# Two of four pairs of input rows loaded through ScalarE's DMA queue

**Profiler page.** How to read it: one execution, slowest core, us unless ns; L and a number is a source line. 1 busy time by engine, 2 the same in 40 slices (tenths; PEclk the granted TensorE clock), 3 DMA queues, 4 the chain that set the end, 5 groups by cost and what they waited for, 6 DMA issues and landing times.

```text
span 521.3 us, 8001 instructions
## 1 busy us (share of the span) xinstructions
PE 480.8 (92%) x2384; PEld 286.8 (55%) x2384; DVE 325.3 (62%) x574; ACT 230.9 (44%) x355; POOL 207.5 (40%) x152
## 2 busy tenths in 40 slices
PE   6574977889999999999999999999999999999995
PEld 4331646645666666655555555555555555555553
DVE  1768483755444468577786766656566666666664
ACT  1296653644555554533345433334333433343431
POOL 1006575557633332345334332333232433243423
PEclk9798795699999999999999999999999999999999
DMA  2391002002222220653444343333433334333310
GB/s 60 73 179 28 1 1 61 0 2 44 75 75 73 73 74 31 154 141 90 93 108 113 82 106 85 97 79 98 92 103 97 96 82 97 83 92 92 93 49 9
DMA packets 51393, 40.16 MB, mean 77 GB/s; under 512 B 30991, under 2 KB 50347, under 8 KB 51371
## 3 DMA queue, kind: packets, MB, share of 16 engines
q1 hardware_dynamic: 50791, 39.81, 32.5%
q10 hardware_dynamic: 580, 0.07, 0.1%
HBM read 30.31 MB, written 3.42 MB: 65 GB/s over the span
## 4 chain that ended last, share of the span: by engine, by line
PE 78%; POOL 6%; DVE 5%; ACT 4%; SPq 3%; DMA 2%; issue 1%; POOLq 0%; DVEq 0%
PE ps L925 20%; PE ps L935 18%; PE ps L926 16%; PE ps L810 7%; PE ps L821 6%; PE ps L943 2%; POOL band_a L404 2%; ACT th L509 2%; SPq L225 2%; PE ps L762 1%; POOL ln_sq L394 1%; POOL ln_c L391 1%; POOL ln_s L409 1%; SPq L227 1%; DMA xk<-in_x 1%
## 5 line engine op out<-in xcount | busy, mean ns | idle before, releaser
L642 ACT ACTIVATE sil<-ps 128x496 f32<-128x496 f32 x192 | 112.2, 585 | 180.7 <-PE ps L926 180.6
L1295 DVE TENSOR_TENSOR prod<-sil,ps 128x496 f32<-128x496 f32 x192 | 128.6, 671 | 96.9 <-ACT sil L642 91.5
L455 POOL TENSOR_TENSOR acc<-acc,res 128x496 f32<-128x496 f32 x72 | 92.4, 1284 | 168.8 <-DVE res L1305 168.8
L925 PE MATMUL ps<-x,w_hi 128*128 (+1 forms) x384 | 158.5, 413 | 1.0 <-DVE prod L1295 1.0
L926 PE MATMUL ps<-x,w_lo 128*128 (+1 forms) x384 | 148.8, 388 | 0.0
L925 PEld LDWEIGHTS ps<-x,w_hi 128*128 128x128 f32 x384 | 72.1, 188 | 76.9 <-DVE prod L1295 59.3
L935 PE MATMUL ps<-prod,w_s 128*64 128x496 f32 x384 | 101.0, 605 | 0.4 <-DVE prod L1295 0.4
L926 PEld LDWEIGHTS ps<-x,w_lo 128*128 128x128 f32 x384 | 72.3, 188 | 10.6
L580 ACT ACTIVATE att<-ps 108x744 f32<-108x744 f32 (+1 forms) x56 | 43.4, 790 | 49.1 <-PE ps L810 49.1
L1305 DVE TENSOR_TENSOR res<-ps,db 128x496 f32<-128x496 f32 x84 | 56.0, 667 | 1.4 <-PE ps L935 1.4
L821 PE MATMUL ps<-att,xs 108*64 108x372 f32 (+1 forms) x224 | 46.1, 499 | 0.9 <-DVE o_t L1141 0.5
(11 more groups left out here) (136 smaller groups left out, 455.1 us busy)
## 6 DMA issues: line engine op xcount, KB each, us to landing
db<-dt_d SPq DMA_DIRECT2D x96, 248.0 KB, 4.1
xs<-xn_all SPq DMA_DIRECT2D x16, 189.0 KB
x<-x_s SPq DMA_DIRECT2D x8, 371.0 KB, 3.0
w_f<-in_L_ffn_w SPq DMA_DIRECT2D x4, 512.0 KB
h_c<-h_d SPq DMA_DIRECT2D x12, 124.0 KB
xk<-in_x SPq DMA_DIRECT2D x8, 174.0 KB
out<-fin SPq DMA_DIRECT2D x11, 124.0 KB
h_d<-h_s SPq DMA_DIRECT2D x8, 162.0 KB
```

What stands on the lines that cost most here:

```text
L455: nc.gpsimd.tensor_tensor(acc[:], acc[:], res[p % 2][:], ALU.add).then_inc(add_done, 1)
L642: nc.scalar.activation(sil[e % 2][:], ps[:, e % 2, 0:CH], ACT.Silu).then_inc(sil_done, 1)
L925: nc.tensor.matmul(ps[:, 2 * j + k, 0:CH], w_hi[j][:, e, :], xc, start=True, stop=False)
L1295: tt(prod[e % 4][:], sil[e % 2][:], ps[:, 2 + e % 2, 0:CH], ALU.mult).then_inc(prod_done, 1)
```

**Timings so far.**

| what | value |
|---|---|
| time, median of 3 (lowest to highest) | 525.24 us (523.29 to 528.24) |
| the profiled execution: its own time / its span | 523.15 us / 521.3 us |
| granted TensorE clock, mean of the span | 0.962 |
| busy: PE / VectorE / ScalarE / GpSimd | 480.8 / 325.3 / 230.9 / 207.5 us |
| chain that ended last, issue of `xk` on SyncE (L225, L227) | 2% and 1% of the span |
| DMA issues on ScalarE before `v_col`: four token weights, `b_col` | 1.82 to 5.49 us |
| ScalarE: table load / `qb` / `kx` / copy of `x_t` in two pieces | 1.28 / 0.88 / 0.79 / 0.95 us |
| VectorE: nine sums of queries and keys of a pair (L1038) | 7.80 us |
| first sums of pair 0 / of pair 1 begin | 17.06 / 26.41 us |
| ScalarE's copy of pair 0's scores (L515) begins | 39.56 us |
| SyncE's first issue of weights / of `w_f` begins | 23.14 / 25.02 us |

**Computes.**

```python
key = einsum('nwsc,cu->nwsu', x_win, W_key)          # x_win: windows of 9 rows
qry = einsum('nwc,cu->nwu', x_ctr, W_qry)
score = einsum('nwsu,u->nws', tanh(qry[:, :, None, :] + key + b), v)
h = einsum('nwsc,nws->nwc', x_win, softmax(score, axis=2))
h = h + attention(layernorm(h))                      # sigmoid(q k^T) k
h = h + ffn(layernorm(h))                            # top 2 of 16 gated experts
```

**Modification.** The issues of pairs 1 and 3 move from SyncE's program into ScalarE's, behind `v_col` and ahead of ScalarE's first computation. The transfers, their number and their sizes stay as they are.

```diff
+    def load_x(queue, p):
+        for b in range(2):
+            xb = x[2 * p + b]
+            rows = bass.AP(xb.tensor, xb.offset, [[C, KW], [TW * C, NT - 1], [1, C]])
+            queue.dma_start(xk[:, p, 0:NT - 1, b, :], rows).then_inc(x_loaded[p], 16)
+        rows = bass.AP(x.tensor, x.offset + (2 * p * L + (NT - 1) * TW) * C, [[C, TL + WIN - 1], [L * C, 2], [1, C]])
+        queue.dma_start(xk[0:TL + WIN - 1, p, NT - 1, :, :], rows).then_inc(x_loaded[p], 16)
+
     @block.sync
     def _(sp):
-        for p in range(NPAIR):
-            for b in range(2):
...
+        for p in range(0, NPAIR, 2):
+            load_x(sp, p)
...
         act.dma_start(b_col[:], twice(b_tok)).then_inc(bias_loaded, 16)
         act.dma_start(v_col[:], twice(v_tok)).then_inc(bias_loaded, 16)
+        for p in range(1, NPAIR, 2):
+            load_x(act, p)
```

**Forecast.** The first 40 us were taken as bound by the input rows' arrival, then ScalarE. The first tanh 5 us late, with 4 us from VectorE's later sums as a similar figure, gave +4.3 us: 529.5 us, range 521.5 to 534 us.

**Outcome.** The kernel now needs 3.5% more time.

The changed kernel took 543.25 us (median of 4 runs, 541.03 to 545.62) where the kernel before took 524.26 us (4 runs, 523.10 to 528.24): a ratio of 1.035, 95% interval 1.027 to 1.043. It is slower, by 19.0 us between the medians. The profiled execution took 541.66 us with a span of 539.7 us, against a span of 521.3 us before, so the two traces differ by 18.4 us.

The account below looks back on a forecast made before the run.

Parts of the forecast that it names:

- a second queue brings no rate: Row loads at the start: the even 5.4 us between pairs is a rate limit of the transfers, which a second queue would share.
- the direction: Whole kernel: slower, by +4.3 us; chances 0.40 slower by over 1%, 0.53 within 1%, 0.07 faster by over 1%.
- the shift passes whole to the end: From pair 0's first tanh through the first softmax: dependent work, so a shift of this tanh reaches the end nearly whole.
- ScalarE would be held until 23 to 27 us, say 25.5: ScalarE at the start: six row issues hold its sequencer until then, as the last rows still land at about 25.5 us or later.
- the way from the end of the issues to the first tanh: ScalarE after its issues: table load, `qb`, `kx`, `x_t` copy, `qb`, `kx` take 5.6 us; first tanh at about 31 us.
- The strongest way to the other side: Row loads: queues run independently, pair 2 lands at about 14.7 us, first tanh near 22.7 us, kernel 522 us; no chance given.

**Why the prediction was wrong, step by step.**

**The main cause.** The loss was forecast as 4.3 us and measured as 19.0 us (524.26 to 543.25 us). ScalarE could not compute while its six issues of rows were being made: they held it from 6.05 to 36.83 us, the last three of them for 18.9 us with the transfers of the weights beside them, and its first tanh came at 44.70 us instead of 26.21 us. These 18.5 us are the whole difference of the two traces (span 521.3 to 539.7 us). With all rows on SyncE's queue and in time, and ScalarE merely made to wait until its first computation stood at 41.63 us, the scores' copy came 22.4 us late and the kernel took 549.61 us (ratio 1.046). In the changed kernel the first computation stood at 38.22 us, 3.4 us earlier, and the copy was 18.5 us late, so the hold suffices by itself.

**Right: a second queue brings no rate.** The prediction took the 5.4 us between the arrivals of two pairs of rows for a rate that both queues would share, although the DMA engines looked busy for only 0.34 of the time. With rows on both queues the core moved 72 GB/s, with one queue 77. The Trainium skill has a rule on this (DMA: Bandwidth & Descriptors, "Issuing engines are not separate DMA queues"): transfers run on the same 16 engines, whoever starts them. The trace agrees: the second queue added nothing to the rate.

**Right: the direction, and that the shift passes whole to the end.** The forecast was a slower kernel, though the larger chance, 0.53, went to a change within 1% and 0.40 to more than 1% slower. The prediction said that a shift of the first tanh would reach the end nearly whole; its delay did (18.5 us there, 18.4 us in the span). It did not hold for a gain: with each transfer of rows cut in two, the first tanh came 8.0 us earlier than in the kernel before and the scores' copy 1.8 us earlier, since ScalarE then waited for pair 3's rows.

**Wrong: "ScalarE would be held until 23 to 27 us, say 25.5".** This step took the end of ScalarE's issues from the time at which the last rows landed before. It was held until 36.83 us, 11.3 us longer. The prediction named the cause, the weights now starting ahead of the last rows, but gave it only about 2.4 us (25.5 us, against the 23.10 us at which the last issue of rows ended before). The runs give it 13: pair 3's three issues took 18.9 us with the weights beside them and 5.9 us with the weights held back until the rows had landed, and ScalarE was free at 23.8 us. With the weights held back the ratio to the kernel before fell from 1.035 to 1.013. Between 18 and 28 us SyncE's queue, with the weights, moved 1.41 MB and ScalarE's, with the rows, 0.24 MB. The last issue of 51 KB held ScalarE for 10.33 us beside the weights and for 2.45 us without them.

**Too small: the way from the end of the issues to the first tanh.** The prediction added up ScalarE's own pieces (table load, `qb`, `kx`, a copy of `x_t`, `qb` and `kx` again) to 5.6 us; measured were 7.9 us (36.83 to 44.70 us). The projection of pair 1 on TensorE stands between them and has no term in that sum: it began only when ScalarE had copied out pair 0's `qb`, and its first half took 2.81 us, at a granted clock of 0.50 (1.2 GHz) after TensorE had been idle for 13.15 us. These 2.3 us and the 11.3 us above are the 13.6 us between the predicted first tanh at 31 us and the measured one at 44.70.

**Not in the sum: a row needed first now lands late.** With a shared rate, two queues serve pair 1 and pair 2 side by side, and TensorE, which needs pair 1 next, gets it when both are nearly done. It began its transposes at 23.3 us; before, pair 1 was there at 14.66 and pair 2 at 20.06 us. With only pair 1 on ScalarE's queue ScalarE was free at 17.9 us and then idle for 5.26 us, yet the first tanh came at 31.27 us, 5.1 us late, and the kernel took 529.09 us (ratio 1.011). In the changed kernel this part is hidden behind the hold: the late rows alone would have cost these 5.1 us, and with the rows in time the hold alone would still have cost about the whole 18.5. Curing one of the two would not have been enough.

**The strongest way to the other side, that the two queues would run independently and the kernel take 522 us,** fell with the rate of 72 GB/s on both. That figure turned out to depend on how the transfers are cut, though. When each transfer of 116 partitions was cut into 112 and 4, and each of 102 into 96 and 6, the core moved 146 GB/s between 4 and 8 us, ScalarE was free at 12.4 us, and the kernel took 521.82 us (ratio 0.994, 0.989 to 0.998). The Trainium skill gives a rule for this (DMA: Bandwidth & Descriptors, "Why a DMA increments its semaphore by 16 and not by 1"): a transfer runs on the largest number of engines up to 16 that divides its outer dimensions, and on the lowest-numbered ones. By that rule 116 partitions get 4 engines, 102 get 6, and 112 and 96 get 16, for either queue. The trace agrees in direction: the rate about doubled, and the DMA engines' share rose from 0.32 to 0.68. No trace here shows which engine moved what, so the number of engines is the page's and only the rates and shares are shown; nor was a cut at another place tried, which would tell the partition counts from the mere number of transfers.

What stays open: the times of one kernel spread over about 5 us (522.86 to 528.36 for the kernel before), and they go with the granted clock: its three runs at 528 us had a mean of 0.946 to 0.950, the ten at 523 to 524 us one of 0.962 to 0.965. With the weights held back, the profiled execution fell behind by a further 4.6 us between 98.70 and 214.16 us, with the clock at 0.50 until 115 us, where with only pair 1 moved it was 1.00 from 105 us on and nothing was added. What keeps the clock low for longer in some executions is not shown.

**What to carry to other kernels.**

A DMA issue ahead of an engine's own computation costs that engine all the time for which the issue is held, and this grows with what the DMA engines carry beside it (10.33 us against 2.45 us for one issue here): price it as time of that engine, under the load of that moment. Before a second queue is used for more rate, check whether the rate is one that both would share, and whether the transfer that is needed first then waits for those that are needed later. A steady rate far below what other stretches of the same trace show (72 against 182 GB/s here) with the engines reported a third busy is a reason to look at how the transfers are cut before the choice of queue.

**What the runs showed of the hardware that was not expected.**

- One issue of 51 KB held ScalarE's sequencer for 10.33 us with the weights on the other queue, and for 2.45 us without them. SyncE was slowed as well: two issues, of 16 KB each, took 4.59 us together, against 2.20 us before.
- Cutting each transfer in two made its issue cheaper: twelve issues held ScalarE for 6.3 us in all, six uncut ones for 30.8 us beside the weights and for 17.7 us (6.05 to 23.78 us) with the weights held back.
- The end of an issue says little about the landing under load: with the cut transfers pair 3's last issue ended at 12.37 us and its rows were awaited until 21.73 us, 9.4 us later, against 2.4 us in the kernel before.
